# A decoder layer with a gated delta rule: prologue in pieces, a list of its own and four more banks for the ramp, query norms by products 32 columns wide, couplings loaded by ScalarE's queue

## The chip, the core and the metric

One core of a Trainium2 chip runs the whole layer. The engines are TensorE (PE, with its weight loads PEld), VectorE (DVE), ScalarE (ACT), GpSimd (POOL) and SyncE (SP), which issues the transfers. The metric is the device time of one execution, in microseconds; lower is better. The median of the runs of the kernel before is 2314.63 us.

## The reference, cut to what matters

Sixteen sequences of 128 positions and 256 features go through an attention of the delta-rule kind (16 heads for q and k, 32 for v, 128 wide), a cross attention, and a feed-forward part with ternary weights, each with a residual and a layer norm. Only the first part is touched in what it does.

```python
qkv = hidden_states @ W_qkv.T ; z = hidden_states @ W_z.T
a = hidden_states @ W_a.T ; b = hidden_states @ W_b.T
mixed = silu(causal_conv(qkv, conv_w))          # 4 taps
q = _l2norm(q) * DK ** (-0.5) ; k = _l2norm(k)
g = -jnp.exp(A_log) * softplus(a + dt_bias) ; beta = sigmoid(b)
def step(state, inp):
    state = state * jnp.exp(gt)[..., None, None]
    delta = (vt - einsum('bhk,bhkv->bhv', kt, state)) * bt[..., None]
    state = state + einsum('bhk,bhv->bhkv', kt, delta)
    return state, einsum('bhk,bhkv->bhv', qt, state)
o = o * rsqrt(mean(o * o) + EPS) * norm_w * silu(z)
out = o.reshape(Bn, Sn, VAL_DIM) @ W_out.T
```

## The kernel before, in words

The recurrence over 128 positions is solved in closed form: for each head and sequence a triangular system of 128 rows is built from the Gram products of k and the decays ("couplings"), its 32x32 diagonal blocks are inverted by elimination on POOL, and the rest of the inverse is put together on PE.

A **step** is one pair of value heads (one head g of q and k) and four sequences; there are 64 steps, four (t = 0 to 3) for each of 16 **groups** g. Each engine walks over s and, for each s, over its list in `ORDER` (lines 174 to 201): an entry (part, piece, argument, lead) writes that piece for step n = s + lead. So a lead says how far ahead a piece runs, and the list is the order in which the engine takes the work; an engine never passes over a waiting entry. The parts of a step are:

- **kq** (leads 8 to 10): PE projects keys (tile 0) and queries (tile 1) into bank 0 (`kq_piece`, line 438, `project`, line 431: six products of high and low parts), ACT scales the first tap (615), DVE adds three (745), ACT takes silu (620). For the query norms ACT squares q (627) and PE multiplies each of four 128x128 squares, as weights, by one column of ones (`qq`, 454); DVE reads them (740). PE makes the Gram products (464, 465), DVE takes the diagonal (777), norms and coefficients, a scan of the decays (768), and 16 factors (820, 822). SP spills the couplings to HBM (`spill`, 270: four loads of 32x32 blocks, couplings, read-outs).
- **elim** (leads 4 to 6): SP loads the 128 blocks of a group (282), POOL eliminates (378, 381) in pieces spread over the steps, ACT transposes the result (701), SP stores both forms (`block_store`, 285) and waits for both to land.
- **solve** and **vz** (leads 1 to 3): SP's `prefetch` (295) loads seven sets of blocks (303, 306), then couplings (308) and read-outs (309), into one of two buffers; PE runs z5 (503), upd5, z6, upd6, u (552), with copies on ACT and DVE between. z and v are projected into bank 1, v goes through the taps (641, 745) and is transposed (494) and scaled by the key norm (653).
- **output** (leads -1 to 1): read-out (561), 1/rms by POOL (386), transposition (569), gate, output product (581), sum into attn_acc.

With s from -13 on, the kq pieces of the first eight steps run before the first solve: this stretch is called the **ramp**. All that stands ahead of it in the five programs is the **prologue**: loads (219 to 227), rounding of x on ACT and POOL, gate products on PE (420, after five small loads and the constants), the gates' exponentials and the reciprocal (726), the transposition of the decays (426), their copy (609) and store. After step 63 the cross attention and the feed-forward part run over 16 sequences in the same manner, by a second `ORDER` (980); this is the **tail**.

Two rules set what SP can do when. `spill` waits for the factors of its step. `weights_vz` (253) waits for POOL's split of the weights that it overwrites. All its entries are in one queue:

```python
"sp": [(kq, "spill", 0, 8), (kq, "weights", 0, 9), (elim, "load", 0, 5), (kq, "decay", 0, 9), (elim, "store", 0, 5),
       (solve, "prefetch", 0, 2), (output, "weights", 0, 0), (vz, "weights", 0, 3)],
```

## Time and profile before

| | us |
|---|---|
| median of 3 runs (2313.05 to 2325.88) | 2314.63 |
| the profiled execution | 2317.81 |
| its span, first to last instruction | 2316.0 |
| PE busy / weight loads | 2054.4 / 1679.8 |
| DVE / ACT / POOL busy | 1726.7 / 1451.4 / 1197.3 |
| mean granted TensorE clock | 0.924 |

Busy time is the time in which an engine has an instruction in it; matmuls are pipelined, so PE's busy time also holds the ends of products that overlap the next. The clock is the share of 2.4 GHz that was granted; the profile's records have two levels, 0.5 and 1, and a mean between them says how often each held. In the ramp the mean was 0.70. "SPq" is an instruction that issues a transfer; its duration is that of the issue, and the landing is told apart. A wait for several things is put down to the one that came last.

### The profile page before, as it was taken

The numbers are of one execution on the slowest core, as the hardware profiler recorded it, in microseconds if no ns is written. First come the engines' busy times: TensorE is split into PE (matmuls) and PEld (weight loads), VectorE is DVE, ScalarE is ACT, GpSimd is POOL, SyncE is SP. The second block draws the span as 40 slices with busy tenths as digits, with TensorE's granted clock in tenths as the row PEclk, the third lists the DMA queues.
The fourth block names the chain that finished last, engine by engine and source line by source line (L and its number), as shares of the span: only waits on it lengthen the run. The fifth ranks groups of instructions, "written<-read, shape, count | busy, mean of one in ns | idle before, by whom it ended". The sixth has DMA issues, their size and how long they took to land.

```text
span 2316.0 us, 50778 instructions
## 1 busy us (share of the span) xinstructions
PE 2054.4 (89%) x18648; PEld 1679.8 (73%) x18662; DVE 1726.7 (75%) x3985; ACT 1451.4 (63%) x3791; POOL 1197.3 (52%) x1828
## 2 busy tenths in 40 slices
PE   4447999999999999999999999999999789999995
PEld 3345878888887878888888888878777655566652
DVE  2657878888887878788887888888643468788863
ACT  2113766666666766576666766666666457788864
POOL 3043857667584857667585766658472312223221
PEclk9667999999999999999999999999999878899976
DMA  4225354544534354444534363544424200000000
GB/s 136 93 73 166 118 167 120 165 137 148 157 123 141 114 174 126 151 129 152 159 125 143 117 192 115 157 150 130 123 78 119 85 5 3 2 5 10 7 9 16
DMA packets 264087, 251.21 MB, mean 108 GB/s; under 512 B 201984, under 2 KB 209552, under 8 KB 263328
## 3 DMA queue, kind: packets, MB, share of 16 engines
q1 hardware_dynamic: 263840, 247.97, 34.5%
q8 instruction: 149, 2.44, 0.4%
q14 instruction: 98, 0.80, 0.1%
HBM read 153.23 MB, written 94.67 MB: 107 GB/s over the span
## 4 chain that ended last, share of the span: by engine, by line
PE 56%; DVE 14%; DMA 7%; ACT 7%; issue 6%; SPq 5%; POOL 5%; DVEq 0%; POOLq 0%; ACTq 0%
PE bank L435 13%; PE bank L581 5%; DMA t_blocks<-blk_t 5%; PE bank L552 4%; DVE gamma L768 3%; DVE conv_v L745 3%; PE bank L561 3%; PE bank L1185 3%; PE bank L540 2%; PE bank L531 2%; PE bank L1222 2%; DMA coup_in<-coup_spill 2%; PE bank L464 2%; PE bank L1263 2%; DVE conv_kq L745 2%
## 5 line engine op out<-in xcount | busy, mean ns | idle before, releaser
L745 DVE SCALAR_TENSOR_TENSOR conv_v<-bank,taps,conv_v 128x508 f32<-128x508 f32 (+2 forms) x384 | 284.0, 739 | 151.7 <-ACT conv_v L641 144.9
L381 POOL TENSOR_TENSOR blk<-blk,outer 128x30 f32<-128x30 f32 (+14 forms) x480 | 326.7, 681 | 37.6
L745 DVE SCALAR_TENSOR_TENSOR conv_kq<-bank,taps,conv_kq 128x508 f32<-128x508 f32 (+2 forms) x384 | 284.4, 741 | 73.1 <-ACT conv_kq L615 66.1
L378 POOL TENSOR_TENSOR outer<-blk 128x30 f32<-128x30 f32 (+14 forms) x480 | 237.5, 495 | 27.0
L386 POOL TENSOR_TENSOR orstd<-ovar,minus_half 128x4 f32<-128x4 f32 x128 | 127.4, 1009 | 209.6 <-DVE ovar L849 209.5
L653 ACT ACTIVATE vals<-bank,knorm 128x128 f32<-128x128 f32 x512 | 146.0, 368 | 133.0 <-PE bank L494 131.8
L405 POOL TENSOR_TENSOR gated_lo<-gated,gated_hi 128x512 fp32r<-128x512 f32 x128 | 162.2, 1280 | 124.9 <-ACT gated_hi L693 124.9
L1495 DVE TENSOR_REDUCE x_nmax<-bank 128x2 f32<-128x512 f32 x256 | 170.7, 684 | 60.9 <-PE bank L1222 58.3
L646 ACT ACTIVATE vT<-conv_v 128x512 f32<-128x512 f32 x128 | 80.7, 630 | 194.2 <-DVE conv_v L745 194.1
L435 PE MATMUL bank<-x_hi,vz_hi 128*128 128x512 f32 x512 | 190.7, 454 | 6.6 <-DVE conv_v L745 2.0
L820 DVE SCALAR_TENSOR_TENSOR coup_out<-bank,ncc,gamma 128x128 f32<-128x128 f32 x512 | 175.1, 342 | 1.8 <-DVE ncc L807 1.7
L822 DVE SCALAR_TENSOR_TENSOR read_out<-bank,cc,gamma 128x128 f32<-128x128 f32 x512 | 175.0, 342 | 0.0
L435 PE MATMUL bank<-x_lo,vz_hi 128*128 128x512 f32 x512 | 167.7, 410 | 0.0
L435 PE MATMUL bank<-x_hi,vz_lo 128*128 128x512 f32 x512 | 166.8, 408 | 0.0
L1377 ACT ACTIVATE x_e<-bank 128x512 f32<-128x512 f32 x256 | 140.6, 600 | 39.5 <-PE bank L1248 38.5
L768 DVE TENSOR_TENSOR_SCAN gamma<-decay_b,ident 128x1024 f32<-128x1024 f32 x64 | 159.4, 2490 | 1.0 <-DMA decay_b<-decay_rows 1.0
L615 ACT ACTIVATE conv_kq<-bank,taps 128x512 f32<-128x512 f32 x128 | 87.8, 686 | 107.4 <-PE bank L435 104.5
L366 POOL TENSOR_TENSOR knorm<-ksq,half_pow 128x4 f32<-128x4 f32 x64 | 65.4, 1022 | 173.3 <-DVE ksq L786 170.5
L581 PE MATMUL bank<-wo_hi,gated_hi 128*128 128x256 f32 x512 | 151.9, 297 | 3.4 <-POOL gated_lo L405 3.0
L686 ACT ACTIVATE omat<-bank,orstd 128x128 f32<-128x128 f32 x512 | 146.7, 381 | 1.9 <-POOL orstd L386 0.4
L581 PE MATMUL bank<-wo_lo,gated_hi 128*128 128x256 f32 x512 | 146.3, 286 | 0.0
L581 PE MATMUL bank<-wo_hi,gated_lo 128*128 128x256 f32 x512 | 146.2, 285 | 0.0
(193 smaller groups left out, 5758.9 us busy)
## 6 DMA issues: line engine op xcount, KB each, us to landing
decay_b<-decay_rows SPq DMA_DIRECT2D x64, 512.0 KB, 4.8
coup_spill<-coup_out SPq DMA_DIRECT2D x64, 512.0 KB, 3.4
read_spill<-read_out SPq DMA_DIRECT2D x64, 512.0 KB, 4.6
coup_in<-coup_spill SPq DMA_DIRECT2D x64, 512.0 KB, 3.9
read_in<-read_spill SPq DMA_DIRECT2D x64, 512.0 KB, 4.7
head_vz<-in_w_vz SPq DMA_DIRECT2D x16, 512.0 KB, 3.9
w_blocks<-coup_out SPq DMA_DIRECT2D x256, 32.0 KB, 2.0
blk<-w_blocks SPq DMA_DIRECT2D x16, 512.0 KB, 3.7
```

The source lines that it names most:

```text
L378: TT(part, blk[:, 0:r, r:r + 1].broadcast_to([P, r, wide]), blk[:, r:r + 1, r + 1:BLK].broadcast_to([P, r, wide]), ALU.mult).then_inc(e_st ...
L381: TT(blk[:, 0:r, r + 1:BLK], blk[:, 0:r, r + 1:BLK], part, ALU.add).then_inc(e_step, 1)
L405: TT(gated_lo[:, half, :], gated[:, half, :], gated_hi[:, half, :].bitcast(F32), ALU.subtract).then_inc(gated_split[h], 1)
L435: last = mm(dst[:, :], w[:, tile, k, :], xs[:, k, cols_t], start=(i == 0), stop=(i == len(parts) - 1))
L581: last = mm(bank_b[h][:, b * D:(b + 1) * D], a[:, 4 * h + b * 2 + head, :], w[:, head, :], start=(i == 0), stop=(i == len(parts) - 1))
L653: last = A(vals[:, t % 2, b * 2 + h, :], vz_bank[:, b * P:(b + 1) * P], ACT.Identity, scale=knorm[:, span(n * 4 + b, 1)])
L686: last = A(omat[:, 4 * h + u, :], bank_b[h][:, u * P:(u + 1) * P], ACT.Identity, scale=orstd[:, 4 * h + u:4 * h + u + 1])
L745: return STT(acc[:, :, d:P], cur[:, :, 0:P - d], tap[:, 3 - d:4 - d], acc[:, :, d:P], ALU.mult, ALU.add)
L768: V.tensor_tensor_scan(gamma[:, :], decay_b[:, t % 2, :], ident[:, :], 0.0, ALU.mult, ALU.add).then_inc(scanned, 1)
L820: STT(coup_out[:, u, :], gram_k[:, sl], ncc[:, b, head:head + 1], gamma[:, u * P:(u + 1) * P], ALU.mult, ALU.mult)
L822: last = STT(read_out[:, u, :], gram_q[:, sl], cc[:, b, head:head + 1], gamma[:, u * P:(u + 1) * P], ALU.mult, ALU.mult)
L1495: V.tensor_reduce(nmax[:, i % 2, h, :], top_bank[(i * XH + h) % 2][:, :].rearrange("p (t s) -> p t s", t=2), AX.X, ALU.max, negate=True).t ...
```

## The change

The prologue's pieces on DVE, ACT and PE become entries of a part "gates" in the lists; a second set of lists, `RAMP`, holds for s below 0, and `ORDER` from 0 on, each with its own leads (`LEAD` 13, `TAIL` 3). The list for the tail is turned and a few of its entries moved. In the first seven steps keys and queries have banks 4 to 7. The query norms are made with ones (32 columns) as weights in four column groups, copied by ACT and turned by one transposition. ACT's queue issues the loads of couplings and read-outs. Some waits are added on ACT and DVE for buffers that are written again.

```diff
+    EARLY = 7
+    def kq_dst(n, tile):
+        return (bank_b if tile else bank_a)[n % 2] if n < EARLY else kq_bank
...
-    ones = kept("ones", [P, 1])
+    ones = kept("ones", [P, BLK])
...
+    RAMP = {
+        "pe": [(solve, "u", 0, 0), (vz, "turn", 0, 1), (kq, "proj", 0, 9), (vz, "turn", 1, 1), (output, "o", 1, -2),
+               (solve, "u", 1, 0), (vz, "z", 0, 2), (gates, "turn", 0, 12), (vz, "v", 0, 2), (output, "ot", 0, -2),
+               (output, "ot", 1, -2), (kq, "proj", 1, 9), (solve, "z5", 0, 1), (vz, "z", 1, 2), (solve, "upd5", 0, 1),
+               (solve, "z6", 0, 1), (vz, "v", 1, 2), (kq, "gram", 0, 9), (kq, "qq", 0, 9), (output, "oo", 0, -2),
+               (output, "oo", 1, -2), (kq, "turn", 0, 9), (output, "o", 0, -1), (solve, "upd6", 0, 1)],
...
+                (kq, "square", 0, 9), (solve, "z6", 0, 1), (output, "scale", 0, -1), (kq, "rows", 0, 9),
+                (elim, "turn", 0, 4), (vz, "silu", 1, 2), (vz, "scale", 0, 2), (solve, "u", 0, 1)],
...
     ORDER = {
+        "pe": [(solve, "upd6", 0, 0), (vz, "turn", 0, 1), (kq, "proj", 0, 9), (solve, "u", 0, 0), (vz, "turn", 1, 1),
+               (solve, "u", 1, 0), (output, "o", 0, 0), (vz, "z", 0, 2), (output, "o", 1, 0), (solve, "z5", 0, 1),
+               (vz, "v", 0, 2), (kq, "proj", 1, 9), (solve, "upd5", 0, 1), (output, "ot", 0, 0), (vz, "z", 1, 2),
+               (output, "ot", 1, 0), (solve, "z6", 0, 1), (vz, "v", 1, 2), (kq, "qq", 0, 9), (kq, "gram", 0, 9),
+               (kq, "turn", 0, 9), (output, "oo", 0, 0), (output, "oo", 1, 0)],
+        "act": [(output, "round", 1, -1), (vz, "silu", 1, 1), (vz, "scale", 0, 1), (solve, "prefetch", 0, 1),
+                (solve, "u", 0, 0), (vz, "scale", 1, 1), (solve, "u", 1, 0), (kq, "tap", 0, 9), (output, "square", 0, 0),
...
+        "dve": [(kq, "norm", 0, 7), (output, "add", 0, -2), (vz, "conv", (1, 3), 0), (output, "add", 1, -2),
...
-        "sp": [(kq, "spill", 0, 8), (kq, "weights", 0, 9), (elim, "load", 0, 5), (kq, "decay", 0, 9), (elim, "store", 0, 5),
-               (solve, "prefetch", 0, 2), (output, "weights", 0, 0), (vz, "weights", 0, 3)],
+        "sp": [(elim, "load", 0, 2), (vz, "weights", 0, -3), (elim, "store", 0, 2), (output, "weights", 0, -2),
+               (solve, "prefetch", 0, -1), (kq, "weights", 0, 6), (kq, "decay", 0, 6), (kq, "spill", 0, 6)],
     }
...
     def sp_program(sp_):
-        sp_.dma_start(wab, w_ab).then_inc(loaded, 16)
+        sp_.dma_start(head_kq[:, :, :, :], w_kq[0]).then_inc(kq_loaded, 16)
+        sp_.dma_start(wab, w_ab).then_inc(xT_loaded, 16)
...
-            sp_.dma_start(coup_in[:, par, :, :].rearrange("p u c -> p (u c)"), coup_d[n]).then_inc(s_loaded[par], 16)
-            sp_.dma_start(read_in[:, par, :, :].rearrange("p u c -> p (u c)"), read_d[n]).then_inc(r_loaded[par], 16)
...
     def pe_program(pe):
-        pe.wait_ge(loaded, 16 * N_LOADS)
-        pe.wait_ge(consts, 5)
-        pe.wait_ge(xT_loaded, 16)
+        pe.wait_ge(xT_loaded, 32)
...
+            if n >= EARLY and tile == 1:
                 pe.wait_ge(kq_conv, n * 2 + 1)
+            if 2 <= n < EARLY:
+                if tile == 0:
+                    pe.wait_ge(kq_conv, n * 2 - 3)
+                else:
+                    pe.wait_ge(qeps_ready, n - 1)
...
             for b in range(TB):
-                last = mm(kq_bank[:, b:b + 1], q_square[:, b * P:(b + 1) * P], ones[:, 0:1], start=True, stop=True)
-            last.then_inc(kq_proj, 1)
+                last = mm(kq_dst(n, 1)[BLK * b:BLK * b + BLK, 0:P], ones[:, :], q_square[:, b * P:(b + 1) * P],
+                          start=True, stop=True, tile_position=(0, BLK * b))
+            last.then_inc(q_summed, 1)
+
+        def turn_q(g, t, arg):
+            n = g * PER_G + t
+            pe.wait_ge(q_rows, n + 1)
+            nc.tensor.transpose(kq_dst(n, 1)[:, P:2 * P], q_square[:, 0:P], ident[:, 0:P]).then_inc(q_summed, 1)
...
+        def rows_q(g, t, arg):
+            n = g * PER_G + t
+            act.wait_ge(q_summed, n * 2 + 1)
+            A(q_square[:, 0:P], kq_dst(n, 1)[:, 0:P], ACT.Copy).then_inc(q_rows, 1)
...
+        def prefetch(g, t, arg):
+            n, par = g * PER_G + t, t % 2
+            act.wait_ge(spilled, (n + 1) * SPILLS)
+            if not first(n - 1):
+                for h in range(2):
+                    act.wait_ge(u_done[h], n - 1)
+                    act.wait_ge(o_done[h], n - 1)
+            act.dma_start(coup_in[:, par, :, :].rearrange("p u c -> p (u c)"), coup_d[n]).then_inc(s_loaded[par], 16)
+            act.dma_start(read_in[:, par, :, :].rearrange("p u c -> p (u c)"), read_d[n]).then_inc(r_loaded[par], 16)
...
+            written = {entry[0:3]: 0 for entry in RAMP[name]}
             for s in range(-LEAD - 4, NSTEP + TAIL + 2 * B):
-                for part, piece, arg, lead in STEPS[name]:
-                    if 0 <= s + lead < NSTEP:
-                        step[part, piece]((s + lead) // PER_G, (s + lead) % PER_G, arg)
+                for part, piece, arg, lead in (RAMP if s < 0 else STEPS)[name]:
+                    for n in range(written[part, piece, arg], min(s + lead + 1, 1 if part == "gates" else NSTEP)):
+                        step[part, piece](n // PER_G, n % PER_G, arg)
+                        written[part, piece, arg] = n + 1
```

## Rows read from the trace of the kernel before

**Rows 1.** Windows, ramp and middle: length, busy time of PE, PEld, DVE, ACT, POOL; clock.
```profile
39.60:215.80 176.20, 92.73 (x332) 73.64 (x332) 105.22 (x296) 35.93 (x57) 46.27 (x77) 0.70 0.35 114
215.80:1654.60 1438.80, 1369.22 (x13627) 1186.67 (x13626) 1196.78 (x2908) 962.16 (x2804) 941.35 (x1323) 0.97 0.46 142
```

**Rows 2.** Chain of waits, step 1 of the ramp: start, us, what.
```profile
67.18 2.94 PE bank L435 x6
...
70.15 0.70 ACT conv_kq L615
...
73.92 0.64 ACT q_square L627
...
74.70 1.84 PE bank L454 x8
...
80.19 0.94 DVE diag L777 x8
...
88.65 2.94 PE bank L435 x6
```

**Rows 3.** Timeline of the prologue, all engines.
```profile
9.65 3.90 ACT L595 ACTIVATE x_hi<-attn_acc 128x1024 fp32r<-128x1024 f32 x4 [7.65 <-DMA attn_acc<-in_xT]
...
13.95 13.91 PE L420 MATMUL bank<-vals,attn_acc 128*128 128x64 f32 x64 [13.95 <-DMA nw<-in_norm_w]
...
32.06 3.35 DVE L726 RECIPROCAL beta<-blk 128x512 f32<-128x512 f32 x1
...
32.66 0.63 ACT L601 ACTIVATE blk<-blk 128x512 f32<-128x512 f32 x1
...
39.00 0.60 ACT L609 ACTIVATE gated<-bank 128x512 f32<-128x512 f32 x1 [1.21 <-PE bank L426]
```

**Rows 4.** Windows of three steps (45 to 47) of the middle, columns as in rows 1.
```profile
1375.20:1399.70 24.50, 23.88 (x247) 20.83 (x246) 21.42 (x53) 16.76 (x50) 19.55 (x26) 1.00 0.45 136
1399.70:1424.50 24.80, 24.11 (x246) 20.84 (x245) 21.74 (x53) 16.81 (x50) 20.12 (x30) 1.00 0.40 128
1424.50:1452.80 28.30, 24.05 (x245) 20.83 (x244) 24.09 (x56) 19.18 (x52) 14.20 (x19) 1.00 0.51 152
```

**Rows 5.** The loads of line 308 (couplings): who waited, and time to landing.
```profile
  PE bank L503: 30.9, 14
...
DMA to landing us min/median/max: 3.4/3.9/5.3
```

**Rows 6.** Timelines of ACT, SP and PE at one border of two groups.
```profile
1429.99 2.05 ACT L701 ACTIVATE blk_t<-blk 128x1024 f32<-128x1024 f32 x1 [0.70 <-POOL blk L381]
...
1431.13 0.33 SPq L256 DMA_DIRECT2D head_vz<-in_w_vz  x1
...
1436.82 0.46 SPq L291 DMA_DIRECT2D t_blocks<-blk_t  x1
...
1445.84 1.80 SPq L303 DMA_DIRECT2D inv_r<-x_blocks  x4
...
1447.68 1.44 SPq L306 DMA_DIRECT2D inv_t<-t_blocks  x3
...
1452.82 0.69 PE L503 MATMUL bank<-inv_t,coup_in 32*32 32x32 f32 x32 [2.88 <-DMA coup_in<-coup_spill]
```

**Rows 7.** Timeline of PE: the last Gram product of step 7.
```profile
208.69 0.39 PE L465 MATMUL bank<-kqT 128*128 128x128 f32 x2
```

**Rows 8.** Durations: a row of the chain, and timelines of ACT and PE.
```profile
1417.11 0.44 PE bank L494 x4
...
1443.26 1.14 ACT L653 ACTIVATE vals<-bank,knorm 128x128 f32<-128x128 f32 x4 [2.38 <-PE bank L494]
...
1386.79 0.97 PE L454 MATMUL bank<-ones,q_square 128*128 128x1 f32 x8
...
1387.63 0.47 PE L464 MATMUL bank<-kqT 128*128 128x128 f32 x2
...
2051.74 1.07 PE L1263 MATMUL bank<-x_e,x_v 128*32 128x256 f32 x16
```

More of the change, by code:

```diff
@@ L37 @@
 NBLK = P // BLK
-LEAD = 9
-TAIL = 1
+LEAD = 13
+TAIL = 3
 def delta_attention(nc, keep, ctx, bank, attn_acc, ident, minus_half, x, xT, w_kq, w_vz, w_taps, w_o, w_ab, a_log, dt_bias, norm_w,
@@ L612, in kq_piece, with decays, copy_decay @@
+        def decays(g, t, arg):
+            act.wait_ge(gates_v, 6)
+            for w in range(2):
+                last = A(decay.rearrange("p (g b w) -> p b g w", g=HK, w=2)[:, :, :, w],
+                         gsc.rearrange("p b (g w) -> p b g w", w=2)[:, :, :, w], ACT.Exp, scale=-1.0)
+            last.then_inc(dec_rows_ready, 1)
+        def copy_decay(g, t, arg):
+            act.wait_ge(gates_mm, 2)
+            A(dec_rows, bank[1][:, :], ACT.Copy).then_inc(dec_rows_copied, 1)
         def kq_piece(g, t, tile):
@@ L701, in block_turn @@
                 A(blk_t[:, :, :], blk[:, :, :].rearrange("p a c -> p c a"), ACT.Copy).then_inc(t_done, 1)
-        return {(kq, "tap"): kq_piece, (kq, "silu"): kq_act, (kq, "square"): square_q, (vz, "z"): z_piece,
+        return {(gates, "exp"): exponentials, (gates, "decay"): decays, (gates, "copy"): copy_decay,
+                (solve, "prefetch"): prefetch, (kq, "tap"): kq_piece, (kq, "silu"): kq_act, (kq, "square"): square_q, (kq, "rows"): rows_q, (vz, "z"): z_piece,
                           (vz, "tap"): v_piece, (vz, "silu"): v_act, (vz, "scale"): turn, (solve, "z5"): z5_piece,
@@ L710, in dve_program @@
         STT = V.scalar_tensor_tensor
-        dve.wait_ge(gates_mm, 1)
-        dve.wait_ge(loaded, 16 * N_LOADS)
-        for half in range(2):
-            src = bank[half][:, :].rearrange("p (b h) -> p b h", b=8)
-            V.tensor_tensor(gx[:, half * 8:half * 8 + 8, :], src[:, :, 0:32],
-                            dtb.unsqueeze(1).broadcast_to([P, 8, 32]), ALU.add)
-            last = V.tensor_copy(sp2[:, half * 8:half * 8 + 8, :], src[:, :, 32:64])
-        last.then_inc(gates_v, 1)
-        dve.wait_ge(gates_v, 1)
@@ L870, in oo @@
                             ).then_inc(added[h], 1)
[L872 removed]
+        return {(gates, "read"): read_gates, (gates, "one"): add_one, (gates, "softplus"): softplus, (gates, "beta"): betas,
+                (gates, "first"): first_column, (kq, "qq"): qq, (kq, "conv"): conv_kq_tap, (kq, "scan"): scan, (kq, "diag"): k_diagonal,
                           (kq, "norm"): k_norm, (kq, "inverse"): k_inverse, (kq, "coef"): k_coef, (kq, "minus"): k_minus,
@@ new lines, in cross_and_ffn @@
+        "pool": [(up, "scale", 0, -7), (pre, "spread_v", 0, -2), (setup, "ternary", 0, -6), (last, "rstd", 0, -5),
+                 (pre, "rstd", 0, -1), (down, "scale", 0, -7), (top, "maxima", 0, -2), (setup, "constants", 0, 2),
+                 (end, "rstd", 0, -9), (setup, "clear", 0, -1), (setup, "clear_pad", 0, -1), (back, "mask", 0, -4)],
+        "sp": [(pre, "mask_k", 0, -4), (setup, "weights", 0, 6), (setup, "ternary", 0, -4), (end, "store", 0, -14),
+               (setup, "masks", 0, 1)],
```

287 lines of the change are left out of this document (161 added, 126 removed).

## The prediction

> **What bounds the kernel now.** I read the sums by stage first [rows 1]. In the long middle the PE is the busiest engine, at 95%; in the ramp, 39.6 to 215.8 us, no engine is: PE is busy for 92.7 of 176.2 us and VectorE for 105.2. So the ramp is bound by a chain of waits and the middle mostly by PE's work, and the two are costed apart.
>
> In the ramp I followed the chain of waits through one step [rows 2]. It takes 88.65 - 67.18 = 21.47 us and passes through everything in turn: key projection (its own step, not shown), three taps, query projection 2.94, ScalarE's copy of it 0.70, three taps, silu, square, the norm products 1.84, the Gram products, then VectorE's diagonal and factors. Both projections share one bank, so the second waits until the first has been read by the taps.
>
> In the prologue [rows 3] x lands at 9.65, but the gate products start at 13.95, when the last small load has landed; the reciprocal holds VectorE from 32.06 for 3.35 us, while ScalarE's logarithm, which the softplus behind it needs, was there at 33.29; and the copy of the decay rows, 0.6 us from 39.00, stands ahead of the first projection.
>
> In the middle I took the start of each solve (the 32x32 products of line 503) as the mark of a step. Steps inside a group last 24.5 and 24.8 us with PE busy for 23.9 and 24.1 and VectorE for 21.4 and 21.7; the step that ends a group of four lasts 28.3 (one of each is shown) [rows 4]. From 215.8 to 1654.6 there are 56 steps, so 1438.8 / 56 = 25.69 each [rows 1]. The surplus at the border is a wait: 14 solves waited for the coupling load, 30.9 us together [rows 5]. One border shows where that comes from [rows 6]: the block transposition ends at 1432.04, but SyncE's queue was held until 1431.13 by the load of the next z/v weights (it waits for POOL's split of them), then sent a spill that was overdue, and so stored the transposed blocks only at 1436.82. They landed 9.0 us later, the seven block loads took 3.24 us to issue, the couplings came after them, and PE started at 1452.82 after 2.88 us idle.
>
> **The change, part by part.**
>
> *Prologue.* The products wait only for x and the gate weights. 256 KB of head_kq now go ahead of x; at the rate of the loads shown (2 MB by 9.65) this is some 1.1 us, so they start near 10.75 instead of 13.95: -3.2. The reciprocal is behind the softplus now, and the decay exponentials need only that: the softplus follows the logarithm at 33.3, not the reciprocal at 35.3: -2.0. The projection no longer waits for the copy of the rows (bank 1 takes the transposition): -0.65. Together -5.85. The gate pieces stand ahead of step 0 in every engine's list, so nothing else overtakes. The added reciprocal behind softplus ends some 35 us after the start, ahead of the first tap, and the decay load lands before the first scan: both cost nothing while the first projection takes 2.94 us; without that cover up to 3.35.
>
> *Ramp.* Steps 0 to 6 put key and query into four banks, two for each, by turns. Then the query projection and its copy run beside the key's taps: 2.94 + 0.70 with gaps = 3.69 off the chain. Square and norm products now stand behind the Gram products on PE, with ScalarE's row copy and one transposition; all this runs beside the diagonal: 76.54 - 73.92 = 2.62 off the chain, 0.2 on it again for the read on VectorE. A step falls by 6.1 to 15.4 us. What is late next is VectorE: diagonal to taps, two sets of taps, silu and the Gram products. Gain for the first step 6.3, for six more 36.6, with the prologue 48.8. I give back 12 of it: the transposition of group 0's blocks stands on ScalarE behind the row copy of step 7, where it used to run before that step's query taps. Before, the Gram products of step 7 ended at 209.1 [rows 7] and the first solve began 6.8 later; now 2.05 + 9.0 + 3.24 + a landing of 3.4 at most must follow them [rows 5, 6], 16 or so with a quieter queue: +9. And step 7 shares its banks again and carries four z/v projections in PE's list ahead of its Gram products: +3 (between -2 and +7, as the granted clock is at its upper or, as for most of the ramp, its lower level, where a projection takes 2.94 us). Net -37: the first solve at 179, between 172 and 190.
>
> *Middle, borders.* SyncE's list puts the weight load three steps later against the block stores, and the spill behind the prefetch; the couplings leave SyncE for ScalarE's queue. Then the store follows the transposition: 1432.04 + 9.0 + 3.24 + at most 3.4 is 1447.7, and PE was free at 1452.82 - 2.88 = 1449.94 [rows 6]. The wait goes, and with it what the lower clock behind it costs. The mean step becomes that inside a group, (24.5 + 24.8) / 2 = 24.65. POOL's order is otherwise as before: the last elimination rows stand behind the second 1/rms of the step.
>
> *Middle, query norms.* Eight passes with the squares as weights occupied 1387.63 - 1386.79 = 0.84 us. Now ones are the weights, 32 columns wide, in four column groups. The nearest row is the tail's sum over 32 columns: 16 passes over 256 columns in 1.07 [rows 8], so eight over 128 take at most 0.54 and at least a quarter of the 1.07; 0.40 between, as neither end is nearer. The one transposition takes 0.44 / 4 = 0.11 [rows 8]. Saved: 0.33 us a step. ScalarE's row copy, 128x128, is bounded by a quarter of 1.14, 0.3, and by the 512-column copy, 0.7 [rows 2, 8]; it is hidden by the Gram products between the norm products and the transposition. Without that cover PE stands for up to 0.7 a step.
>
> *Middle, two loads issued by ScalarE.* Not in the trace on that engine. Bounds: nothing, if it falls into ScalarE's idle third, and two issues of 0.5 us on the chain, 1.0 a step. I take nothing: they stand behind the first scaling of values and ahead of the copy of u, which waits for a projection and u's own products on PE anyway. 24.65 - 0.33 = 24.3 a step: 56 x (25.69 - 24.3) = 78.
>
> *Tail.* LEAD, TAIL and the leads are shifted together and the list is turned by a few entries; the waits and the depth between a batch's pieces stay. I take 0, bounds -8 and +8 (the new spread of the weight rounding).
>
> **Sum**: 2316.0 - 37 - 78 = 2201 us of span, 2202.8 with the 1.8 around it. The profiled execution (2317.8) stands 3.2 above the median (2314.6), so 2200.
>
> **The rivals.**
>
> *The borders stay* (0.17). The rows speak for a queue held by another wait, not by the couplings; but if the stores still meet the spills' traffic, moving the couplings saves only their two issues, 0.9 us at each of 14 borders: 25.69 - 0.22 - 0.33 = 25.1 a step, 31 us, and 2247. The Trainium skill, "DMA: Bandwidth & Descriptors", section "Issuing engines are not separate DMA queues", speaks for this: transfers issued by several engines share the same 16 DMA engines, and only issue time is saved. By that rule the gain of this part is these 0.9 us a border; no run here shows loads from two queues yet.
>
> *PE alone binds* (0.12). If the new order also takes the 0.6 us that PE idles inside a step [rows 4], a step is 24.5 - 0.6 - 0.33 = 23.6, that is -117, and with a full clock in the ramp -44: 2154. Against it: VectorE is busy 21.4 to 21.7 and has waits of its own in every step.
>
> *The steps get no shorter* (0.12). If the list leaves VectorE waiting (the key taps start only after ScalarE's u copies, the last value taps behind the first output add), the mean stays near 25.7: only the ramp remains, 2278. At 26.3 the ramp's gain is eaten and nothing is left to measure (0.04 of the 0.12).
>
> *Slower: the couplings come late in every step* (0.07). They were issued a step ahead; now they are issued behind the first scaling, while PE has turn, two solves, two readouts and two projections left before the next solve: 1424.50 - 1417.55 = 6.95 us in the trace, of which the scaling takes 1.14 [rows 4, 8]. So they may take 5.8 us less the wait for ScalarE, say 5.6. They landed in 3.4 to 5.3 us [rows 5], which speaks against; the 9.0 of the blocks shows that a loaded queue can double this. Each us over 5.6 costs 63 us, and from 7.4 on the whole gain is gone; at 8.0 the time is 2200 + 151 = 2351.
>
> **How the numbers follow.** My forecast, ramp and borders, has 0.52. Its own bounds (first solve 172 to 190, step 24.0, with half of PE's idle time gone, to 24.65, tail +-8) give 2168 to 2238. The range 2150 to 2265 takes in the rival of the borders and most of the one where PE alone binds; the two others lie outside. A measurement of this kernel tells about 0.5% from no change. Faster by more: 0.52 + 0.17 + 0.12 + 0.08 = 0.89; same 0.04; slower 0.07.
>
> **What would show it.** Right: gate products near 10.8 us, first projection near 34, ramp steps of 15 to 16 us, first solve near 179, steps of about 24.3 without a longer one every fourth, and no solve waiting for the coupling load. Wrong: ramp steps near 18 or more, because PE stands at the transposition of the norms; a first solve near 200, because ScalarE's block transposition is later than I think; a wait for the couplings in most steps; VectorE idle for over 3 us in a step.

## The result, and the profile after

The changed kernel takes 2220.95 us (median of 4 runs, 2215.52 to 2224.55) against 2320.26 us for the kernel before on the same chip: a ratio of 0.956, 95% interval 0.9501 to 0.962. The forecast was 2200 us, in a range of 2150 to 2265. The profiled execution took 2220.3 us, its span 2218.5; the table shows where the 97.5 us between the two spans lie (the starts of the solves divide the span, as in the prediction):

| stage | before | after | difference | forecast |
|---|---|---|---|---|
| start to the first solve | 215.9 | 168.3 | -47.6 | -37 |
| first to 57th solve, 56 steps | 1438.8 | 1366.9 | -71.9 | -78 |
| 57th to last solve, 7 steps | 155.3 | 165.5 | +10.2 | 0 |
| last solve to the end | 506.0 | 517.8 | +11.8 | 0 (-8 to +8) |
| span | 2316.0 | 2218.5 | -97.5 | -115 |

The windows of these four stretches, the first one counted from 34 us on, answer to [rows 1] (same columns). PE's granted clock in the middle is 1.00 where it was 0.97: the waits after which it used to fall are gone. In the ramp no engine is full, as before.

```profile
34.00:168.30 134.30, 77.59 (x352) 59.95 (x350) 109.32 (x301) 39.49 (x68) 46.23 (x77) 0.77 0.48 158
168.30:1535.20 1366.90, 1330.94 (x13673) 1139.99 (x13672) 1196.54 (x2903) 963.57 (x2850) 867.78 (x1323) 1.00 0.48 149
1535.20:1700.70 165.50, 145.45 (x1451) 120.42 (x1450) 66.48 (x112) 99.62 (x315) 69.33 (x101) 0.93 0.33 95
1700.70:2218.50 517.80, 450.84 (x3187) 292.08 (x3186) 354.95 (x661) 348.99 (x610) 126.76 (x303) 0.86 0.04 14
```

The timeline of the prologue answers to [rows 3]. The gate products begin at 10.65 us, with the landing of x; the softplus (line 813) follows the logarithm (line 658) at once, the reciprocal stands behind both, and the first projection begins ahead of the copy of the decay rows (line 669), 6.2 us earlier than before (39.65 us).

```profile
10.65 13.92 PE L452 MATMUL bank<-vals,attn_acc 128*128 128x64 f32 x64 [10.65 <-DMA attn_acc<-in_xT]
...
29.36 0.63 ACT L658 ACTIVATE blk<-blk 128x512 f32<-128x512 f32 x1
...
30.02 0.69 DVE L813 SCALAR_TENSOR_TENSOR omat<-blk_t,blk 128x512 f32<-128x512 f32 x1 [1.30 <-ACT blk L658]
...
31.36 3.35 DVE L819 RECIPROCAL beta<-blk 128x512 f32<-128x512 f32 x1
...
33.44 1.20 PE L467 MATMUL bank<-x_hi,kq_hi 128*128 128x512 f32 x2
...
33.82 0.60 ACT L669 ACTIVATE gated<-bank 128x512 f32<-128x512 f32 x1 [1.27 <-PE bank L460]
```

The chain of waits through one step of the ramp (start, us, what) answers to [rows 2]. From one set of Gram products to the next it takes 72.79 - 57.65 = 15.14 us, and neither a projection, nor ScalarE's copy of one, nor a norm product is left on it. What is left is Gram products, VectorE and one silu.

```profile
57.65 0.79 PE bank L512 x2
...
61.47 0.94 DVE diag L866 x8
...
72.11 0.64 ACT kqT L685
...
72.79 0.79 PE bank L512 x2
```

In the middle, three steps in a row answer to [rows 4], the third being the one that ends a group of four. It takes 24.9 us, where it took 28.3.

```profile
1266.20:1290.80 24.60, 23.95 (x248) 20.52 (x249) 22.03 (x54) 16.97 (x51) 17.94 (x25) 1.00 0.55 167
1290.80:1315.40 24.60, 23.96 (x248) 20.40 (x249) 21.71 (x54) 16.73 (x51) 20.75 (x31) 1.00 0.40 123
1315.40:1340.30 24.90, 23.87 (x248) 20.52 (x249) 21.20 (x53) 18.69 (x52) 9.89 (x16) 1.00 0.51 164
```

No solve of these 56 steps waits for couplings any more ([rows 5] had 14 such waits). The timeline of the border in that third step, ScalarE and SyncE, answers to [rows 6]: the transposed blocks are stored at 1323.84, as the transposition ends, and the loads that wait for both stores go out 2.6 us later, not 9.0. The couplings, now issued from ScalarE's queue, land in 3.7 us (median, the page's list of issues), against 3.9.

```profile
1321.74 2.07 ACT L781 ACTIVATE blk_t<-blk 128x1024 f32<-128x1024 f32 x1 [0.17 <-POOL blk L415]
...
1323.84 0.32 SPq L328 DMA_DIRECT2D t_blocks<-blk_t  x1
...
1326.45 1.80 SPq L340 DMA_DIRECT2D inv_r<-x_blocks  x4
```

```profile
coup_in<-coup_spill ACTq DMA_DIRECT2D x64, 512.0 KB, 3.7
```

The query norms on PE's timeline answer to the third and fourth row of [rows 8]: from 1301.60 to the next product 0.35 us. What the transposition (line 501) takes shows from the start of the last pair of Gram products to the first output product: 1303.87 - 1303.62 = 0.25 us here, and 1389.41 - 1389.27 = 0.14 in the kernel before (second view), which has no transposition between them. So it takes 0.11, and the norms together 0.46 where they took 0.84.

```profile
1301.60 0.42 PE L494 MATMUL bank<-q_square,ones 128*32 128x128 f32 x8
1301.95 0.49 PE L512 MATMUL bank<-kqT 128*128 128x128 f32 x2
...
1303.62 0.39 PE L513 MATMUL bank<-kqT 128*128 128x128 f32 x2
1303.84 0.27 PE L501 MATMUL bank<-ident,q_square 128*128 128x128 f32 x1
1303.87 0.36 PE L636 MATMUL bank<-wo_hi,gated_hi 128*128 128x256 f32 x1
```

```profile
1389.27 0.39 PE L465 MATMUL bank<-kqT 128*128 128x128 f32 x2
1389.41 0.36 PE L581 MATMUL bank<-wo_hi,gated_hi 128*128 128x256 f32 x1
```

### The profile page after: what moved, and what is told of

Same layout as the page of the kernel before. It is cut to its first block, busy times and chain, and to the rows that moved or that the text cites. A ratio compares the mean times of both kernels' runs of the same rounds, so it can differ in the third digit from the quotient of the medians.

```text
span 2218.5 us, 51381 instructions
## 1 busy us (share of the span) xinstructions
PE 2020.0 (91%) x18726; PEld 1627.4 (73%) x18726; DVE 1734.1 (78%) x3985; ACT 1462.6 (66%) x3855; POOL 1128.8 (51%) x1828
## 4 chain that ended last, share of the span: by engine, by line
PE 40%; DVE 22%; POOL 13%; ACT 11%; issue 9%; DMA 3%; SPq 1%; DVEq 0%; POOLq 0%; ACTq 0%
PE bank L467 7%; PE bank L636 5%; DVE conv_v L834 4%; DVE coup_out L911 3%; POOL blk L415 3%; DVE conv_kq L834 3%; DVE read_out L913 3%; POOL outer L412 3%; PE bank L1340 3%; PE bank L1277 3%; PE bank L1355 3%; PE bank L1314 2%; POOL orstd L420 2%; PE bank L593 2%; PE bank L607 2%
## 5 line engine op out<-in xcount | busy, mean ns | idle before, releaser
L834 DVE SCALAR_TENSOR_TENSOR conv_kq<-bank,taps,conv_kq 128x508 f32<-128x508 f32 (+2 forms) x384 | 283.5, 739 | 12.4 <-ACT conv_kq L678 5.4
L415 POOL TENSOR_TENSOR blk<-blk,outer 128x30 f32<-128x30 f32 (+14 forms) x480 | 251.0, 523 | 37.6
L512 PE MATMUL bank<-kqT 128*128 128x128 f32 x512 | 112.5, 304 | 43.0 <-ACT kqT L685 43.0
L748 ACT ACTIVATE omat<-bank 128x128 f32<-128x128 f32 x512 | 136.8, 299 | 18.0 <-PE bank L616 17.2
L857 DVE TENSOR_TENSOR_SCAN gamma<-decay_b,ident 128x1024 f32<-128x1024 f32 x64 | 146.0, 2282 | 0.0
```

What stands on the lines that cost most here:

```text
L415: TT(blk[:, 0:r, r + 1:BLK], blk[:, 0:r, r + 1:BLK], part, ALU.add).then_inc(e_step, 1)
L834: return STT(acc[:, :, d:P], cur[:, :, 0:P - d], tap[:, 3 - d:4 - d], acc[:, :, d:P], ALU.mult, ALU.add)
```

## Experiments

Three questions were open: what took the long border steps away, what each part of the ramp and the norms is worth, and where the 22 us at the end went. One table for all runs. The times by stage are in us and of one profiled execution of each kernel; "ratio" is that of the timed runs to the kernel before on the same chip, with its 95% interval. Names with e are the changed kernel with something undone or altered, those with b the kernel before with one part of the change.

| kernel | first solve | 56 steps | last 7 | tail | span | ratio |
|---|---|---|---|---|---|---|
| before | 215.9 | 1438.8 | 155.3 | 506.0 | 2316.0 | 1 |
| changed | 168.3 | 1366.9 | 165.5 | 517.8 | 2218.5 | 0.956 |
| a0 changed again | 168.4 | 1369.2 | 166.6 | 518.5 | 2222.7 | 0.963 (0.954 to 0.972) |
| e1 loads by SyncE | 171.3 | 1371.1 | 162.4 | 513.7 | 2218.5 | 0.960 (0.957 to 0.964) |
| e2 weights sooner | 167.5 | 1371.0 | 161.6 | 528.3 | 2228.4 | 0.963 (0.958 to 0.967) |
| e3 both | 169.1 | 1369.4 | 164.7 | 513.8 | 2217.0 | 0.962 (0.957 to 0.967) |
| e4 old norms | 171.9 | 1376.8 | 166.4 | 513.8 | 2228.9 | 0.957 (0.952 to 0.962) |
| e5 one bank | 197.9 | 1372.2 | 167.2 | 518.2 | 2255.5 | 0.968 (0.963 to 0.973) |
| e6 old tail order | 167.3 | 1372.4 | 162.8 | 501.7 | 2204.2 | 0.951 (0.944 to 0.958) |
| e7 POOL, 1/rms first | 169.0 | 1472.7 | 165.3 | 528.4 | 2335.4 | 0.999 (0.994 to 1.003) |
| e8 POOL's old list | 166.6 | 1458.5 | 168.9 | 528.1 | 2322.1 | 0.997 (0.994 to 1.000) |
| b1 loads by ScalarE | 219.0 | 1399.8 | 158.1 | 492.9 | 2269.8 | 0.984 (0.979 to 0.989) |
| b2 POOL's new list | 221.1 | 1528.2 | 157.6 | 497.5 | 2404.4 | 1.035 (1.028 to 1.042) |
| b3 weights later | 221.0 | 1405.3 | 155.3 | 496.2 | 2277.8 | 0.989 (0.981 to 0.997) |

**The measure: the changed kernel again.**

> The changed kernel itself once more, unaltered, as the measure for the others of this call and for how far two executions of the same code differ stage by stage. All theories: within 0.3% of 2221; first solve at 168 to 171, 1367 to 1372 us to the 57th solve, 162 to 166 for the last seven steps, 514 to 528 from the last solve to the end, that last by how many of the tail's batches meet the lower granted clock.

The stages came out so, but for 166.6 us in the last seven steps (166 expected). The timed runs did not: 2221.3 to 2244.8 us with a median of 2233.3, which is 0.55% above 2221, so two sets of runs of one and the same code can differ by more than the 0.3% allowed. Seven profiles have the changed lists on PE, ScalarE, VectorE and POOL in the middle and the new norms (changed, a0, e1, e2, e3, e5, e6): 1366.9 to 1372.4 us, mean 1370.3. In this stage I read nothing into a difference under 6 us.

**The border, SyncE's part undone in the changed kernel (e1, e2, e3).** The edits, cut to the lists and the two loads, e3 having both. In e2 and e3 the weight load stands two steps sooner against the stores, as before the change, but behind the spill, where it stood ahead of it; the decay loads stay where the change put them:

```diff
 e1  sp, behind the inv_t loads of prefetch:
+    sp_.dma_start(coup_in[...], coup_d[n]).then_inc(s_loaded[par], 16)
+    sp_.dma_start(read_in[...], read_d[n]).then_inc(r_loaded[par], 16)
     act: (vz, "scale", 0, 1),
-    (solve, "prefetch", 0, 1),
 e2  sp: (elim, "load", 0, 2),
-    (vz, "weights", 0, -3),
     ... (kq, "spill", 0, 6),
+    (vz, "weights", 0, 0)
```

> The changed kernel, but the couplings and the read-outs of a step are issued by SyncE again, right behind its seven block loads; SyncE's order (the z/v weight load two steps later against the block loads than before the change) stays. Theory: the order on SyncE made the long fourth steps go, and the engine that issues the couplings is worth nothing but its issue time. Then the solves follow each other by 24.4 us as in the changed kernel (1367 us from the first to the 57th) and the time is 2212 to 2230, against 2221. Rival: the couplings had to leave SyncE, because behind the block loads of a group's first step they are late whatever the weights do: 14 borders of about 2 us each come back, 25.0 us a step, 2250. Beside that: the last seven steps took 165.5 us in the changed kernel against 155.3 before. If that is the load that ScalarE issues late (one solve waited 6.6 us for it), they fall towards 155 here; if it is the new order on the engines, they stay at 165.

> The changed kernel, but the z/v weight load stands where it stood before the change in SyncE's list: right behind the block loads of a step, two steps sooner against them. ScalarE still issues the couplings. Theory: this load, which waits for POOL's split of the weights before, is what held SyncE's queue at the border, so the block stores and loads are late again and the long fourth steps come back, 25.4 us a step or more, 2275 to 2295. Rival: with the couplings on another queue the border is cured whatever holds SyncE, since the solve that was late waited for the couplings alone: 24.4 us a step, 2221.

> The changed kernel, with both undone: SyncE issues the couplings and the z/v weight load stands two steps sooner. Theory (the weight load is the cause, the queue of the couplings worth only issue time): the same as with the weight load alone put back, within 15 us of it: 2275 to 2295. Rival (the two add up): clearly longer than each of the two alone, 25.7 us a step or more, over 2295. If neither of them brings the long fourth steps back, the borders went with the order on the other engines: 24.4 us, 2221.

None of the three brought a long step back: 1371.1, 1371.0 and 1369.4 us for the 56 steps, the measure of the changed kernel itself. My theory for e2 and e3 fell, and in the changed kernel these two parts of the change are worth nothing that can be measured. The timeline of SyncE at a border of e3 shows why: the weight load goes out at 1319.58, 3.9 us ahead of the blocks, and holds nothing. In its list of waits SyncE waited 14 times, 308.9 us in all, for POOL's split of the weights in the kernel before, and in e2 and e3 never.

```profile
1319.58 0.79 SPq L294 DMA_DIRECT2D head_vz<-in_w_vz  x1
1323.44 0.32 SPq L326 DMA_DIRECT2D x_blocks<-blk  x1
```

That load waits for POOL's last split of the weights before it. POOL's timelines, first of the kernel before (the border of [rows 6]), then of e3 (the border above): in the old list the split stood behind the last elimination rows, and SyncE was released by it at 1431.13; in the new list it is done 10 us ahead of the block store. That the blocks are ready sooner against the solve is not the reason: the transposition ends 20.8 us ahead of the next solve in the kernel before (border of [rows 6]) and some 16.4 us ahead of it in the changed kernel and in e3.

```profile
1430.38 0.73 POOL L338 TENSOR_TENSOR vz_lo<-head_vz,vz_hi 128x256 fp32r<-128x256 f32 x1
```

```profile
1312.48 0.74 POOL L370 TENSOR_TENSOR vz_lo<-head_vz,vz_hi 128x256 fp32r<-128x256 f32 x1
```

**The border, one part alone in the kernel before (b1, b3).**

```diff
 b1  sp prefetch: the loads of coup_in and read_in left out; in act, as in the changed kernel:
     (vz, "scale", 0, 2),
+    (solve, "prefetch", 0, 2),
 b3  sp: (kq, "decay", 0, 9),
+    (vz, "weights", 0, 0),
     (elim, "store", 0, 5), (solve, "prefetch", 0, 2), (output, "weights", 0, 0),
-    (vz, "weights", 0, 3)
```

> The kernel before, with one part of the change alone: ScalarE issues the couplings and the read-outs, behind the first scaling of values; SyncE's list is otherwise untouched. Theory: SyncE is still held by the weight load at the border, the block loads come late, and only issue time is saved: 25.5 us a step, 2300 to 2318 against 2320. Rival: the couplings alone were late, so the border goes with them: 24.65 us a step, 2262. Slower if the couplings issued by ScalarE come late in every step: over 2330.

> The kernel before with one part of the change alone: the z/v weight load moved in SyncE's list to just ahead of the block stores of the step two later, as the changed kernel has it; SyncE still issues the couplings, and all other lists are the old ones. Theory (the prediction's): this load waits for POOL's last split, which ends at 1431.1 us behind the last elimination rows, and holds the spill and the block stores; with it out of the way the store follows the block transposition at once, and the fourth step falls from 27.6 to about 25 and the one behind it from 25.9 to about 24.2, 1380 us to the 57th solve in place of 1439, 2260. Rival (what counts is that the couplings leave SyncE, which alone gave 39 us): the border stays, over 2300. Between the two, 2275 to 2300: the queue is still held by something else at the border.

Each alone takes away about half of what the whole change took from these steps: b1 39.0 us, b3 33.5 us, of 71.9 (the two together were not run in the kernel before). The mean length of a step by its place in a group (first to fourth, in us) shows what goes where:

| kernel | first | second | third | fourth |
|---|---|---|---|---|
| before | 25.89 | 24.49 | 24.80 | 27.56 |
| b1 | 24.21 | 24.49 | 24.81 | 26.44 |
| b3 | 25.72 | 24.51 | 24.84 | 25.31 |
| changed | 23.92 | 24.25 | 24.58 | 24.86 |

In b1 SyncE is still held by the weight load and the stores still land 7.5 us after their issue (timeline of SyncE, 1305.48 to 1312.97); the solve now waits for the block loads instead of the couplings, 14 times (the list of waits, 219 to 1619 us). So the fourth step stays long; my theory of 2300 us or more was wrong, because the couplings at the end of that late queue cost more than their issue time. More than half of the gain lies in the first step. There PE is busy nearly throughout in the kernel before, but at a granted clock of 0.90 (mean over the 14 first steps, between the levels 0.5 and 1), behind waits of 30.9 / 14 = 2.2 us at the border; in b1, behind waits of 14.7 / 14 = 1.05 us, the clock there is 0.99.

```profile
1299.77 0.35 SPq L256 DMA_DIRECT2D head_vz<-in_w_vz  x1
...
1305.48 0.72 SPq L291 DMA_DIRECT2D t_blocks<-blk_t  x1
1312.97 2.07 SPq L303 DMA_DIRECT2D inv_r<-x_blocks  x4
```

```profile
PE bank L501 <- DMA inv_t<-t_blocks: 14.7, 14, 2.0
```

In b3 no solve waits for a load at all, though SyncE still issues the couplings last. The store follows the transposition at once and lands in 2.85 us (timeline of SyncE). The fourth step fell as forecast (about 25), the first one not (24.2 expected), so that the 56 steps missed the forecast of 1380 us by 25. In 13 of the 14 first steps PE waits for POOL's split of the key weights (line 332), 15.6 us together, and the granted clock is 0.96 there.

```profile
1408.75 0.32 SPq L291 DMA_DIRECT2D t_blocks<-blk_t  x1
1411.60 1.80 SPq L303 DMA_DIRECT2D inv_r<-x_blocks  x4
```

```profile
PE bank L435 <- POOL kq_lo L332: 15.6, 13, 1.5
```

**POOL's list (e7, e8, b2).** Was it POOL's order that freed SyncE, and is it worth more?

```diff
 e7  pool: ... (elim, "rows", 2, 4),
-    (elim, "rows", 3, 4), (output, "rstd", 0, 0), (vz, "split", 0, 2), (vz, "split", 1, 2), (output, "rstd", 1, 0),
+    (output, "rstd", 0, 0), (output, "rstd", 1, 0), (elim, "rows", 3, 4), (vz, "split", 0, 2), (vz, "split", 1, 2),
     (elim, "rows", 4, 4), ...
 e8  pool: the whole middle list of before, leads less 1, in the changed kernel
 b2  pool: the whole middle list of the changed kernel, leads plus 1, in the kernel before
```

> The changed kernel, with POOL's list altered: both 1/rms of a step stand ahead of the third lot of elimination rows and of the two splits of z/v weights. In the changed kernel's chain of waits the second 1/rms stands behind 3.9 us of weight split in one step of four, with ScalarE's scaling and PE's transposition behind it. Theory: POOL closes these steps, and they get 1 to 2 us shorter: 24.0 us on the mean, 2200 to 2210. Rival: VectorE, busy for 22 of 24.6 us, closes them right behind it, and nothing is gained: within 6 us of 2221. Slower if POOL now waits for the output variance with the elimination rows queued behind it: 24.6 us or more, over 2230.

> The changed kernel with POOL's middle list of the kernel before (its leads shifted by one with the rest); all other lists stay new, the block loads' weight load late and the couplings with ScalarE. Undoing SyncE's order and its queue had brought no long fourth step back. Theory now: POOL's order made them go (all lots of elimination rows of a step in POOL's waits for the output variance, the splits of the z/v weights done early, so that SyncE is free when the blocks come). Then the fourth step goes back to 26.4 us or more as in the kernel before with ScalarE's loads, 1400 us to the 57th solve, 2250 or more. Rival: the order on PE, ScalarE and VectorE (the solve stands later against the block transposition) did it, and POOL's does not matter: 1367 to 1372, 2221. Since moving POOL's two 1/rms ahead of rows cost 110 us, a third way is that the old list does not fit the new ones at all: over 2280.

> The kernel before with POOL's list of the changed kernel alone (leads shifted by one). Theory (POOL's order cures the border by itself): no solve waits for the couplings, the fourth step falls from 27.6 to about 25 and the one behind it from 25.9 to about 24.2, 1395 us to the 57th solve in place of 1439, 2275. Rival (the couplings behind SyncE's held queue are a cause of their own, worth 39 us when ScalarE loads them): the border stays at 27 or more, 2305 to 2320. Slower, over 2330, if the new list does not fit the old ones.

All three are slower, as the third way of each expectation had it: 102, 88 and 89 us more in the 56 steps than their base (1370.3, 1370.3 and 1438.8). In e7 POOL waits 3.8 and 1.9 us for the two variances of a step with the rows queued behind them, and the splits of the gated output (line 439), which PE's output products need, come 9 us after the second of them (timeline of POOL):

```profile
1375.99 1.01 POOL L420 TENSOR_TENSOR orstd<-ovar,minus_half 128x4 f32<-128x4 f32 x1 [3.84 <-DVE ovar L940]
1378.94 1.01 POOL L420 TENSOR_TENSOR orstd<-ovar,minus_half 128x4 f32<-128x4 f32 x1 [1.94 <-DVE ovar L940]
...
1389.01 2.50 POOL L439 TENSOR_TENSOR gated_lo<-gated,gated_hi 128x512 fp32r<-128x512 f32 x2
```

In e8 POOL waits 340.6 us for variances in these steps (192.8 in the changed kernel), and the first step of a group, 29.2 us now, has PE waiting for the split of the key weights (list of waits, 168 to 1620 us):

```profile
POOL orstd L419 <- DVE ovar L939: 340.6, 110, 7.4
...
PE bank L466 <- POOL kq_lo L360: 39.4, 13, 3.2
```

So the five lists go together, and the time of POOL's old or new one can't be priced alone. But b2 answers the first question: POOL's new list is all that it changes, and SyncE is free. Its weight load, at its old place, still waits for the split 14 times, but goes out 12 us ahead of the store; the store follows the transposition at once and lands in 2.6 us, as the timeline of SyncE at one border shows, and by the list of waits no solve waits for a load. How far the list reaches alone at the old pace is not shown, since the steps got longer: the first step of a group falls to 24.0 us on the mean, but the third and the fourth take 29.8 and 30.5, and POOL waits 203.9 us in all for the sums behind the key norms, where it waited 45.8 in the kernel before.

```profile
1281.88 0.33 SPq L257 DMA_DIRECT2D head_vz<-in_w_vz  x1
...
1294.07 0.32 SPq L292 DMA_DIRECT2D t_blocks<-blk_t  x1
1296.65 1.80 SPq L304 DMA_DIRECT2D inv_r<-x_blocks  x4
```

**The ramp with one bank (e5).**

```diff
-    EARLY = 7
+    EARLY = 0
```

The two waits that guard the change of banks at the first solve go with it.

> The changed kernel, but with one bank for key and query in every step of the ramp (as before the change), in the new order. Forecast by the steps of the prediction: the four banks are worth 3.7 us a ramp step and the order 2.4, so a step goes from 15.2 to 18.9 and the first solve from 168 to about 194, 2247. Rival: the banks carry all of it, because without them the new order waits too: steps of 21.4, first solve at 205 to 215, 2258 to 2268. Rival: the order carries it: first solve under 180, under 2233.

The step is as forecast: the Gram products of steps 0 to 3 begin at 46.4, 65.3, 84.3 and 103.3 us, so 19.0 a step. The first solve is at 197.9, 3.9 us later than forecast; most of that lies behind step 6. The chain of waits has the query projection and its copy back, 80.58 + 0.70 - 77.61 = 3.67 us with the gap; the norm products stay off it. Of the 6.3 us that a step gained, the banks carry 3.8 and the order 2.5.

```profile
77.61 2.94 PE bank L467 x6
...
80.58 0.70 ACT conv_kq L674
```

**The old query norms (e4).**

```diff
 qq: for b in range(TB):
-    mm(kq_dst(n, 1)[BLK * b:BLK * b + BLK, 0:P], ones[:, :], q_square[:, b * P:(b + 1) * P], ...)
+    mm(kq_dst(n, 1)[:, b:b + 1], q_square[:, b * P:(b + 1) * P], ones[:, 0:1], ...)
-    (kq, "turn") on pe, (kq, "rows") on act
```

> The changed kernel, but the query norms come from products with the squares as weights and one column of ones, as before the change (no row copy on ScalarE, no transposition on PE). PE gets 0.84 us of norm products in place of 0.36 + 0.03. Theory: the steps of the changed kernel are closed by a chain through VectorE, POOL and ScalarE, and PE's 0.45 us went into PE's waits: steps of 24.4 to 24.5 us, 2221 to 2229. Rival: PE binds the middle, so that the 0.45 us come back in every step: 24.86 us, 56 x 0.45 = 25 us more, 2246. Third: ScalarE's row copy and the wait for it cost more than they give, and the time falls below 2215.

1376.8 us, 6.5 over the mean of the seven others and 4.4 over the longest: 0.12 us a step (0.08 against the longest), by one execution. That is the first theory's side, if just above its 24.5 us a step. The rival's 25 us counted 0.03 for the transposition; with 0.11 it is 0.38 x 56 = 21, still far from what was measured. PE is busy for 24.03 us a step (window below, 1345.66 / 56) against 23.77 in the changed kernel, so of the 0.38 us of occupied time some 0.26 were busy time at all, and half of that went into PE's waits. ScalarE pays 0.17 us a step for the row copy.

```profile
171.90:1548.70 1376.80, 1345.66 (x13616) 1181.77 (x13616) 1201.29 (x2903) 954.29 (x2794) 865.91 (x1323) 1.00 0.48 147
```

**The old order in the tail (e6).**

```diff
-    TAIL = 3
+    TAIL = 2
 cross_and_ffn: ORDER of pe, act, dve, pool as before the change; sp's leads less 1, its order as changed
```

> The changed kernel, with the order of the tail's pieces on PE, ScalarE, VectorE and POOL of the kernel before (SyncE's tail list and all of the attention part stay changed). From the last solve to the end the changed kernel takes 517.9 us, the one before 506.0: 5.8 us of it up to the first output of a batch, 5.8 us in the batches, where every fourth one takes 26.1 in place of 24.4 us at a granted clock of 0.93. Theory: the turned lists cost this: 506 us again, no long fourth batch, 2209. Rival: the lists are the same order in the end and the 12 us come from how the attention part now ends, so 518 us stay, 2221.

The tail takes 501.7 us, 16 less, and no batch of its steady part is long. The windows of two batches of the changed kernel and one of e6 (columns as in [rows 1]) show the difference there: PE is busy for 24.15 of 24.50 us in the turned lists and for 23.05 of 24.10 in the old ones with the same products, and in two of eight batches the granted clock is lower on the mean, which is 1.6 us of time each. The eight batches of the steady part (divided where the products of x_src begin) hold 5.9 of the 16 us; 7.0 lie in the seven ahead of them and 3.3 in the last.

```profile
2023.50:2048.00 24.50, 24.15 (x188) 15.65 (x187) 21.07 (x42) 20.99 (x36) 6.92 (x17) 1.00 0.03 8
...
2072.40:2098.50 26.10, 25.75 (x188) 16.56 (x187) 20.93 (x40) 20.93 (x36) 6.88 (x17) 0.93 0.02 8
```

```profile
1991.10:2015.20 24.10, 23.05 (x186) 15.21 (x186) 20.83 (x41) 20.59 (x35) 6.89 (x17) 1.00 0.02 8
```

Over all runs the two tail orders do not overlap: 492.9 to 506.0 us (mean 498.9) in five profiles with the old one, 513.7 to 528.4 (mean 520.1) in nine with the new one. e6 is the fastest kernel here by its profile (2204.2 us); the intervals of the timed ratios of e6 (0.944 to 0.958) and of the changed kernel (0.950 to 0.962) overlap, so the timed runs alone don't settle it.

## Why the prediction was right, and where not

**Prologue: right.** The products moved from 13.95 to 10.65 us (10.75 forecast), the projection to 33.44 (near 34 forecast). The reciprocal ended at 34.71 and held nothing up.

**Ramp: right in the step, too careful in what is given back.** The first Gram products came 12.4 us earlier (5.85 + 6.3 forecast), the six steps behind them were 37.6 us shorter (36.6), and e5 gives the banks' share as the prediction had worked it out. The step that failed is "I give back 12". For step 7, which shares its banks again, I had added 3 us; it came out 3.0 us shorter than before (19.6 against 22.6); that the order's share is left when the banks' is not fits this, as e5's 2.5 us does. For the transposition I had added 9 us, with the 9.0 us in which the stores landed before as the largest of its terms. It did start behind the row copy, at 156.58 us, but its store landed in 2.8 us, and the first solve came straight behind a projection on PE, having waited for no load. From the start of step 7's Gram products to the first solve it took 14.3 us against 8.8, so 5.5 were given back here, and 2.5 in all.

**Borders: the size was right, but in the changed kernel neither of the two cures was needed.** The surplus of the border steps went, as forecast, and b3 shows that the cause was the one read from [rows 6]: the weight load that holds SyncE ahead of the stores. But I put the cure down to SyncE's list and the couplings' new queue; e1 to e3 show that the new order on the other engines, with POOL's splits 10 us ahead of the store, cures it without either, and b2 that POOL's list alone frees SyncE. "POOL's order is otherwise as before" is the sentence that failed: the splits moved across the elimination rows, three of the four a step ahead by their leads, and I had not compared their places. That the size came out all the same is in part luck. Two smaller misreadings stand beside it: followed through the queue, the weight load moved two steps against the stores and not three, and the spill has the same place between prefetch and store in both lists.

The rival that the couplings' new queue saves issue time alone is true in the changed kernel (e1: 1371.1 us against 1366.9 and 1369.2) and false in the kernel before (b1: 39.0 us, 2.8 a border, where 0.9 were allowed). The Trainium skill, "DMA: Bandwidth & Descriptors", section "Issuing engines are not separate DMA queues", says that a second issuing engine saves only the time on the sequencer. Both runs agree with it as to the transfer (3.7 us to landing from SyncE in e1, 3.5 from ScalarE in b1, medians); what b1 gained is time on a sequencer too, but that of an engine which was held by a wait for another load, and such a wait is no small thing beside the transfer.

**Query norms: right on PE, oversized in the step.** 0.38 us were taken from PE's occupied time (0.33 forecast), and 0.12 us from the step, by e4's one execution. The step as put, "Saved: 0.33 us a step", took PE's time for the step's. VectorE is busy for 21.2 to 22.0 us of a step, and by the chain of waits of the page (shares of the span, below) PE has 40% of it, VectorE 22%, POOL 13% and ScalarE 11%: they take turns on the chain, and of the 0.26 us of busy time that PE saved half became waits. The mean of 24.41 us against 24.3 forecast hides this, because the new order took 0.1 to 0.2 us elsewhere: b1's first three steps of a group and b3's fourth give a mean of 24.70 without the borders, an estimate; less 0.12 for the norms that is 24.58, where the seven profiles have 24.47 (1370.3 / 56). For the same reason the rival by which PE alone binds, at 23.6 us, did not come.

```profile
PE 40%; DVE 22%; POOL 13%; ACT 11%; issue 9%; DMA 3%; SPq 1%; DVEq 0%; POOLq 0%; ACTq 0%
```

**The end: two terms were missing, +22 us.** "I take 0" for the tail was wrong, and by more than its bounds: the turned lists are not the same order. They cost 16 us between e6 and the changed kernel (21 between the means of all profiles); in the steady part they keep PE busy for 1 us more in a batch. The last seven steps, in which key and query have run out, had no term at all. They take 155.3 to 158.1 us in all four profiles with the old lists on PE, ScalarE and VectorE, and 161.6 to 168.9 in the ten with the new ones, so these lists are what is left as the cause. POOL's list is not the cause (e8 168.9 with the old, b2 157.6 with the new), nor is SyncE's (e1 to e3). In the chain of waits of the changed kernel (start, us, what) the output products (shown), the last update, u and both value projections stand one behind the other, with no key projection left to fill PE between. That this is how the lists cost time is a reading of the chain; which neighbour in them costs most was not tried. The slower rival, couplings that come late, shows in one of these seven steps alone: a load of 6.61 us from 1624.40, where 5.6 had been allowed.

```profile
1595.49 3.26 PE bank L636 x24
...
1624.40 6.61 DMA coup_in<-coup_spill
```

The errors cancel in part: -10.6 us in the ramp, +6.1 in the middle, +10.2 and +11.8 at the end, together +17.5 us.

## What to carry to other kernels

When a list of pieces is written anew for one engine, look up for every piece that another engine's queue waits for (here POOL's weight split, for SyncE's load) which pieces it has crossed: here that alone freed the queue, and the two edits that were made for it were then worth nothing. A saving on the busiest engine is worth what the next engine leaves of it, so price it by the idle time of the others in the same window. An order made for the steady state has to be priced in the run-out as well, where some pieces are missing and the list is another one.

## What the hardware showed beside that

The second of the two block stores landed in 9.0 us in the kernel before and 7.5 in b1, where a weight load, four block spills, two full spills and a decay load went out of SyncE's queue in the 5.7 us ahead of the second store, and in 2.6 to 3.0 us in the changed kernel, e3 and b3, where at most one load had gone out in the 4 us ahead of the first (all at the borders shown; over all 14 borders 5.7 to 9.0 us in the first two kernels, 2.6 to 3.9 in the other three). b3 differs from the kernel before in the place of the weight load alone. So the queue that had to catch up cost twice: it held the stores for 4.8 us (1432.04 to 1436.82 in [rows 6]), and behind it the second took 6.4 us longer to land than in the changed kernel.

PE's clock fell here while PE had work in every record. In two of the eight steady batches in the tail of the changed kernel the granted clock went to its lower level (0.50) for some 3.5 us, while PE was busy throughout (2.00 us in the last window below, and 1.90 to 2.00 us of each of the three windows of 2 us ahead of it). The eight products of line 1277 that fell into it took 3.53 us, where they take 1.92 in the batches at a clock of 1.00. Which batches meet a lower clock moves the tail of one and the same order from one execution to the next: 506.0 us in the kernel before, 492.9 in b1, whose tail is the same code. One batch early in the tail and one near its end make 10.7 us of these 13.1, at a mean clock of 0.76 and 0.65 in the kernel before and 1.00 in b1. The windows of the early one, first of before, then of b1:

```profile
1942.40:1969.50 27.10, 24.87 (x169) 15.87 (x169) 20.52 (x36) 18.62 (x31) 7.92 (x15) 0.76 0.01 2
```

```profile
1908.30:1931.30 23.00, 20.31 (x168) 13.30 (x168) 20.39 (x36) 18.82 (x31) 8.23 (x15) 1.00 0.01 3
```

```profile
2080.00:2082.00 2.00, 2.00 (x6) 1.55 (x6) 1.30 (x2) 0.90 (x2) 0.00 (x0) 0.50 0.00 0
```
